# Rotated pairing of the layer-0 additions, column sums of a weight block on TensorE and ScalarE, and an earlier variance in the step

## The chip, the cores and the metric

The kernel runs on one NeuronCore of a Trainium2 chip. The metric is the device time of one execution in microseconds; the lower, the better. The engines are named as in the profile: PE (TensorE, matmuls; PEld its weight loads), DVE (VectorE), ACT (ScalarE), POOL (GpSimd), and SP (SyncE, which here only issues DMAs).

## The reference

Two layers of the same kind are applied to `x` of shape 32 x 384 x 56 x 56: a group normalisation over 32 groups of 12 channels, then a depthwise convolution, then the residual addition.

```python
def reference(x, L0_conv_pe, L0_conv_weight, L0_conv_bias, L1_conv_k):
    # layer 0: 56 taps down the height, circular, position term pe
    def _L0_conv_ref(x, pe, weight, bias):
        xp = x + pe
        x_cat = jnp.concatenate([xp, xp[:, :, :H - 1, :]], axis=2)
        out = lax.conv_general_dilated(x_cat, weight, ..., feature_group_count=C)
        return out + bias[None, :, None, None]
    # layer 1: 3x3, padding 1, depthwise
    def _gn(v, G=32, eps=1e-5):
        g = v.reshape(B_, G, C_ // G, H_, W_)
        m = jnp.mean(g, axis=(2, 3, 4), keepdims=True)
        s = jnp.var(g, axis=(2, 3, 4), keepdims=True)
        return ((g - m) / jnp.sqrt(s + eps)).reshape(v.shape)
    x = x + _L0_conv_ref(_gn(x), L0_conv_pe, L0_conv_weight, L0_conv_bias)
    x = x + _L1_conv_ref(_gn(x), L1_conv_k)
    return x
```

## The kernel before, in words

**Tiling.** A unit is one group of 12 channels and one half of the images (16 of 32), so there are 64 units. A unit lies in SBUF as a tile `X[128, 12, 16, 28]`: the partitions hold the 56 rows of the height twice (even columns of the width in partitions 0 to 63, odd ones in 64 to 127), and partition `ONE` = 56 of each half holds a row of ones. Six such tiles rotate. Each convolution is a matmul with a banded or circular 56 x 56 matrix as the weight, one per channel. Layer 0 takes one matmul per half and channel (`layer0`, line 415). Layer 1 takes three per half and channel: `centre` (line 382), `neighbours` (390) and `far_neighbours` (398); the last two read the other half. Each is 448 columns in f32 (432 for the last), and each appears as two matmul records. `centre` and `layer0` use the two diagonal quadrants of the array, the other two kinds the off-diagonal ones, so that a matmul of the first kind and one of the second run at the same time.

**Phases and steps.** All engines follow one hand-written schedule. Phase `v` has 12 steps `i`. In step `i` of phase `v` PE computes layer 0 of channel `i` of unit `v` and, 30 channels later (`LAG`), layer 1: `neighbours` and `far_neighbours` of one channel and `centre` of the next. In every step PE's order is: neighbours, centre, (sums), far_neighbours, layer0, (sums). Unit `u` of layer 1 therefore begins in step 6 of phase `u + 2`. The small matmuls into the PSUM tile `sums` add up the statistics over the partitions: those of layer 0 of unit `v+1` in step 3, those of layer 1 of unit `v-1` in step 9. They are split in two parts, of which the first (`begin_sums`) stands ahead of `far_neighbours` and the second (`end_sums`) behind `layer0`.

**What DVE does in a phase.** `add_conv1` (line 331, two channels of layer 1, 896 elements) in every even step, after that step's `far_neighbours`; `centre` two steps later waits for it (`x2_done`), since only two PSUM tiles `conv1` rotate. `add_conv0` (line 322) adds layer 0 of two channels (896 elements) in steps 1, 4, 7 and 10, and of one channel (448) in steps 2, 5, 8 and 11; `layer0` three channels later waits for it (`x1_done`). Besides: nine `bn_stats` (line 273; three in step 0, one in step 3, two in step 6, three in step 8), `variance` of layer 0 in step 3 and of layer 1 in step 9, the reciprocals `scale` (line 304) of layer 0 in step 4 and of layer 1 in step 10, `sum_gain` (line 279) in step 5, and in odd phases `sum_w0` (line 284) in step 7.

**Normalising.** From `scale` on, POOL makes `SHIFT` (line 640) and normalises 14 of the 16 images (line 644), first of layer 0 of unit `v+1`, then of layer 1 of unit `v-1`; ACT normalises the other two. The results lie in three rotating tiles `XN`. PE waits for them ahead of a unit's first `layer0` (step 0) and first `centre` (step 6). ACT also makes the other statistics (lines 528 to 532), and from `sums` the negative mean, the mean's square and the deviation (lines 551 to 560), from which `scale` follows.

**Constant rows.** Every second unit has a new weight block `W0[128, 12, 59]`. Row `ONE` of it has to hold, for each channel, the convolution of `pe` plus the bias, and column `OUT` = 57 of it the sum of each row over the outputs, since output row 56 of `layer0` collects the total of a channel. 12 small matmuls (`constant_rows`, line 472; six in step 11 of an even phase, six in step 0 of the next) make the rows, ACT copies them (`copy_rows`, line 577), four DMAs put them into place (`place_rows`, line 208), and DVE adds up the columns (`sum_w0`). The block itself is loaded by SP (`reload_w0`, line 182) in an even phase.

## Time and profile before

| | us |
|---|---|
| median of 3 runs | 1315.28 (1314.0 to 1315.46) |
| the profiled execution, its own time | 1313.22 |
| its span | 1311.4 |
| PE busy | 1267.1 (97%), 14848 matmul records |
| DVE busy | 1141.7 (87%) |
| ACT busy | 1142.6 (87%) |
| POOL busy | 1102.3 (84%) |

The span is the stretch between the first and the last instruction of the profiled execution; 1.8 us of its time lie around it. A busy share is an average over the span. PE's matmuls are pipelined, so 97% does not say that they follow each other as closely as they can: what counts is how far apart the same matmul of two phases starts, and what the later one waited for. That is read from the timelines of single engines, in which each row gives the start, the time taken, the instruction, how many were merged into the row, and in brackets the engine's idle time ahead of it with what ended it. The granted TensorE clock was 0.995 of full speed over the span.

### The profile page before, as it was taken

The numbers are of one execution on the slowest core, as the hardware profiler recorded it, in microseconds if no ns is written. First come the engines' busy times: TensorE is split into PE (matmuls) and PEld (weight loads), VectorE is DVE, ScalarE is ACT, GpSimd is POOL, SyncE is SP. The second block draws the span as 40 slices with busy tenths as digits, with TensorE's granted clock in tenths as the row PEclk, the third lists the DMA queues.
The fourth block names the chain that finished last, engine by engine and source line by source line (L and its number), as shares of the span: only waits on it lengthen the run. The fifth ranks groups of instructions, "written<-read, shape, count | busy, mean of one in ns | idle before, by whom it ended". The sixth has DMA issues, their size and how long they took to land.

```text
span 1311.4 us, 41868 instructions
## 1 busy us (share of the span) xinstructions
PE 1267.1 (97%) x14848; PEld 723.0 (55%) x14848; DVE 1141.7 (87%) x1921; ACT 1142.6 (87%) x4644; POOL 1102.3 (84%) x1910
## 2 busy tenths in 40 slices
PE   3699999999999999999999999999999999999998
PEld 1255555555555555555555555555555555555655
DVE  6778999988899899899988889999988998988853
ACT  4679999999999999999999999999999999999740
POOL 1588988988988999898898998989989899988942
PEclk9899999999999999999999999999999999999999
DMA  9469999999999999999999999999999999998433
GB/s 373 149 226 329 324 314 330 323 332 330 328 318 316 330 331 328 332 328 312 331 324 323 328 332 317 323 329 321 331 332 329 317 325 331 327 329 304 178 149 149
DMA packets 123361, 402.67 MB, mean 307 GB/s; under 512 B 15120, under 2 KB 16656, under 8 KB 123152
## 3 DMA queue, kind: packets, MB, share of 16 engines
q1 hardware_dynamic: 123104, 399.99, 87.4%
q8 instruction: 118, 1.93, 0.6%
q14 instruction: 91, 0.75, 0.2%
q10 hardware_dynamic: 48, 0.01, 0.0%
HBM read 220.85 MB, written 176.16 MB: 303 GB/s over the span
## 4 chain that ended last, share of the span: by engine, by line
PE 92%; POOL 3%; DMA 2%; DVE 1%; issue 1%; SPq 0%; ACT 0%; DVEq 0%; POOLq 0%; ACTq 0%
PE conv L390 26%; PE conv L415 22%; PE conv L382 21%; PE conv L398 20%; POOL XN L644 3%; DMA X<-x 2%; PE sums L472 1%; DVE X L322 1%; PE sums L439 1%; PE sums L450 0%; SPq L178 0%; PE sums L432 0%; DVE ST L273 0%; PE sums L455 0%; PE sums L447 0%
## 5 line engine op out<-in xcount | busy, mean ns | idle before, releaser
L644 POOL TENSOR_SCALAR XN<-X,NEG,SCALE 128x336 f32<-128x336 f32 x1776 | 1078.1, 626 | 22.7 <-PE conv L398 22.3
L390 PE MATMUL conv<-XN,W 64*56 64x448 f32 x3072 | 741.9, 541 | 0.1
L415 PE MATMUL conv<-XN,W 64*57 64x448 f32 x3072 | 722.8, 543 | 11.5 <-POOL XN L644 6.2
L382 PE MATMUL conv<-XN,W 64*56 64x448 f32 x3072 | 720.2, 541 | 3.4 <-POOL XN L644 2.8
L398 PE MATMUL conv<-XN,W 64*56 64x432 f32 x3072 | 714.8, 527 | 0.0
L331 DVE TENSOR_TENSOR X<-conv,X 128x896 f32<-128x896 f32 x384 | 415.1, 1081 | 105.2 <-PE conv L398 101.2
L532 ACT ACTIVATE SKIP<-X 128x336 bf16<-128x336 f32 x1024 | 478.1, 471 | 0.0
L322 DVE TENSOR_TENSOR X<-conv,X 128x896 f32<-128x896 f32 (+1 forms) x512 | 424.0, 829 | 8.0 <-PE conv L415 8.0
L415 PEld LDWEIGHTS conv<-XN,W 64*57 64x57 f32 x3072 | 202.4, 128 | 157.9 <-issue 116.0
L273 DVE BATCH_NORM_STATS2 ST<-X 128x6 f32<-128x336 f32 x593 | 264.4, 490 | 26.9 <-DMA X<-x 26.8
L398 PEld LDWEIGHTS conv<-XN,W 64*56 64x56 f32 x3072 | 234.8, 127 | 92.3 <-issue 50.9
L390 PEld LDWEIGHTS conv<-XN,W 64*56 64x56 f32 x3072 | 219.3, 126 | 95.1 <-PE conv L382 27.6
L382 PEld LDWEIGHTS conv<-XN,W 64*56 64x56 f32 x3072 | 196.1, 126 | 94.1 <-issue 57.2
L528 ACT ACTIVATE SKIP<-X 128x336 bf16<-128x336 f32 x431 | 201.6, 468 | 4.8 <-DMA X<-x 4.8
L529 ACT ACTIVATE SKIP<-X 128x336 bf16<-128x336 f32 x431 | 201.6, 468 | 0.0
L532 ACT ACTIVATION_READ_ACCUMULATOR SKIP<-X 128x1 f32 x1024 | 194.9, 190 | 0.0
L567 ACT ACTIVATE XN<-X,SHIFT,SCALE 128x336 f32<-128x336 f32 x262 | 160.0, 660 | 24.4 <-POOL SHIFT L640 21.6
L640 POOL TENSOR_TENSOR SHIFT<-NEG,SCALE 128x2 f32<-128x2 f32 (+1 forms) x128 | 25.4, 198 | 160.7 <-DVE SCALE L304 150.4
L551 ACT ACTIVATE NEG<-sums 128x16 f32<-128x16 f32 x128 | 23.6, 184 | 82.4 <-PE sums L455 49.1
L529 ACT ACTIVATION_READ_ACCUMULATOR SKIP<-X 128x1 f32 x431 | 80.7, 187 | 0.0
L528 ACT ACTIVATION_READ_ACCUMULATOR SKIP<-X 128x1 f32 x431 | 80.7, 187 | 0.0
L472 PEld LDWEIGHTS sums<-W 64*58 64x58 f32 x768 | 33.0, 132 | 27.0 <-issue 24.7
(40 smaller groups left out, 549.3 us busy)
## 6 DMA issues: line engine op xcount, KB each, us to landing
X<-x SPq DMA_DIRECT2D x384, 448.0 KB, 5.4
out<-X SPq DMA_DIRECT2D x384, 448.0 KB, 4.3
W<-w SPq DMA_DIRECT2D x32, 1008.0 KB, 8.7
W<-w SPq DMA_DIRECT2D x32, 354.0 KB, 6.7
GAIN<-X SPq DMA_DIRECT2D x64, 42.0 KB
W<-ROWS SPq DMA_DIRECT2D x124, 1.3 KB
W<-ROWS ACTq DMA_DIRECT2D x4, 1.3 KB
MARKS<-marks SPq DMA_DIRECT2D x1, 57.5 KB, 1.9
```

Of the source, the lines that this page charges most:

```text
L273: last = nc.vector.bn_stats(ST0[u % 2][:, b].rearrange("p a s -> p (a s)"), X[u % NX][:, :, b, :])
L322: nc.vector.tensor_tensor(x, conv0[:, n % 3 + 1 - channels:n % 3 + 1, 0:N], x, ALU.add).then_inc(x1_done, 1)
L331: nc.vector.tensor_tensor(x, conv1[pair % 2][:, :, 0:N], x, ALU.add).then_inc(x2_done, 1)
L382: nc.tensor.matmul(conv1[q // 2 % 2][LIVE[s], q % 2, 0:N], W1[u // 2 % 2][PART[s], c, 1, :], normalised(1, u)[PART[s], c].rearrange("p b v ...
L390: nc.tensor.matmul(conv1[q // 2 % 2][LIVE[s], q % 2, 0:N], W1[u // 2 % 2][PART[1 - s], c, 2 - 2 * s, :], normalised(1, u)[PART[1 - s], c]. ...
L398: nc.tensor.matmul(bank[:, :, 1 - s:V - s], W1[u // 2 % 2][PART[1 - s], c, 2 * s, :], normalised(1, u)[PART[1 - s], c, :, s:V - 1 + s], st ...
L415: nc.tensor.matmul(conv0[WIDE[s], n % 3, 0:N], W0[u // 2 % 2][PART[s], c, 1:OUT + 1], normalised(0, u)[PART[s], c].rearrange("p b v -> p ( ...
L528: nc.scalar.activation(skip(), x, ACT.Square, accum_out=st[:, b, 0, 0:1])
L529: nc.scalar.activation(skip(), x, ACT.Copy, scale=1.0 / HALF, accum_out=st[:, b, 0, 1:2]).then_inc(act_images, 1)
L532: nc.scalar.activation(skip(), x, ACT.Square, accum_out=ST1[u % 2][:, b:b + 1]).then_inc(act_images, 1)
L567: last = nc.scalar.activation(normalised(l, u)[:, :, b, :], X[u % NX][:, :, b, :], ACT.Identity, bias=SHIFT[l][u % 2][:, at:at + 1], scale ...
L644: last = nc.gpsimd.tensor_scalar(normalised(l, u)[:, :, b, :], X[u % NX][:, :, b, :], negative_mean(l, u)[:, b:b + 1], SCALE[l][u % 2][:, ...
```

## The change

**Pairs of additions.** `add_conv0` adds two channels in steps 2, 5, 8 and 11 and one channel in steps 0, 3, 6 and 9. The condition with which `layer0` waits is turned to match.

**Column sums.** `sum_w0` is gone from DVE. In step 9 of each even phase (and once at the start) PE multiplies the new matrix `COLUMNS` with two columns of the loaded block: four matmuls of 12 columns into free columns of `sums` (`column_sums`). ACT copies the result into column `OUT` of the block (`copy_columns`), ahead of the mean of layer 1 in the same phase, and `constant_rows` waits for that copy. The rows' sums come out of `constant_rows` itself, whose matmuls read columns 1 to 57 in place of 0 to 56. `layer0` waits for the four DMAs of the rows rather than for DVE's sum.

**Variance ahead.** In step 9 the variance of layer 1 stands ahead of the step's addition, and `sum_gain` moves from step 5 to step 7.

```diff
@@ DVE
             def add_conv0(n):
-                channels = 2 if n % 3 == 1 else 1
+                channels = 2 if n % 3 == 2 else 1
@@
-                    if i % 3 > 0 and exists(v):
+                    if i == 9 and exists(v - 1):
+                        variance(1, v - 1)
+                    if i % 3 != 1 and exists(v):
                         add_conv0(n)
@@
-                    if i == 5 and exists(v - 1):
+                    if i == 7 and exists(v - 1):
                         sum_gain(v - 1)
-                    if i == (7 if v > 0 else 1) and rows_group(v - 1) is not None:
-                        sum_w0(rows_group(v - 1))
@@
-                    if i == 9 and exists(v - 1):
-                        variance(1, v - 1)
@@ PE
-                    pe.wait_ge(w0_summed, u // 2 + 1)
+                    pe.wait_ge(rows_placed[u // 2 % 2], 64 * (u // 4 + 1))
                 if n >= 3:
-                    pe.wait_ge(x1_done, n // 3 * 2 - 1 if n % 3 < 2 else n // 3 * 2)
+                    pe.wait_ge(x1_done, n // 3 * 2 - 1 if n % 3 == 0 else n // 3 * 2)
@@
+            def column_sums(g):
+                pe.wait_ge(w0_loaded[g % 2], 16 * (g // 2 + 1))
+                sums_free((1, 2 * g - 3) if exists(2 * g - 3) else (2, g))
+                for s in range(2):
+                    nc.tensor.matmul(sums[WIDE[s], ROWS_END:COLS_END], COLUMNS[PART[s]], W0[g % 2][PART[s], :, 1],
+                                     start=True, stop=False)
+                for s in range(2):
+                    nc.tensor.matmul(sums[WIDE[s], ROWS_END:COLS_END], COLUMNS[PART[s]], W0[g % 2][PART[s], :, 0],
+                                     start=False, stop=True).then_inc(columns_done[s], 1)
@@ constant_rows
-                    pe.wait_ge(w0_loaded[g % 2], 16 * (g // 2 + 1))
+                    pe.wait_ge(columns_copied, g + 1)
@@
+                    if i == 9 and rows_group(v) is not None:
+                        column_sums(rows_group(v))
                     if i == 9 and exists(v - 1):
                         begin_sums(1, v - 1)
@@ ACT
+            def copy_columns(g):
+                for s in range(2):
+                    act.wait_ge(columns_done[s], g + 1)
+                    if exists(2 * g - 3):
+                        act.wait_ge(sums_done[1][s], 2 * g - 2)
+                nc.scalar.activation(W0[g % 2][:, :, OUT], sums[:, ROWS_END:COLS_END], ACT.Copy).then_inc(columns_copied, 1)
@@
+                if v >= EARLY and rows_group(v) is not None:
+                    copy_columns(rows_group(v))
                 if v >= EARLY and exists(v - 1):
                     mean(1, v - 1)
```

In the listings of the program's order a name such as `X0` or `conv1_1` is a tile with its number, `128x896` is the shape written, and the line numbers are those of each kernel's own file (line 331 before is 328 after, 322 is 319, 273 is 275, 296 is 293, 304 is 301, 279 is 281).

DVE in an odd phase, steps 6 to 10, before: `L331` is the addition of layer 1, `L322` that of layer 0, `L304` with `SCALE1` the reciprocal of layer 1.

```order
L331 TENSOR_TENSOR X0<-conv1_1,X0 128x896
L273 BN_STATS ST0_1<-X5 128x6 x2
L322 TENSOR_TENSOR X3<-conv0,X3 128x896
L284 TENSOR_REDUCE W0_1<-W0_1 128x12
L331 TENSOR_TENSOR X1<-conv1_0,X1 128x896
L322 TENSOR_TENSOR X3<-conv0,X3 128x448
L273 BN_STATS ST0_1<-X5 128x6 x3
L296 SCALAR_TENSOR_TENSOR VAR1<-sums,MSQ1 128x16
L331 TENSOR_TENSOR X1<-conv1_1,X1 128x896
L322 TENSOR_TENSOR X3<-conv0,X3 128x896
L304 RECIPROCAL SCALE1_0<-STD1 128x16
```

The same place in the changed kernel, steps 6 to 11.

```order
L328 TENSOR_TENSOR X0<-conv1_1,X0 128x896
L319 TENSOR_TENSOR X3<-conv0,X3 128x448
L275 BN_STATS ST0_1<-X5 128x6 x2
L281 TENSOR_REDUCE NEG0_2<-GAIN 24x16
L328 TENSOR_TENSOR X1<-conv1_0,X1 128x896
L319 TENSOR_TENSOR X3<-conv0,X3 128x896
L275 BN_STATS ST0_1<-X5 128x6 x3
L293 SCALAR_TENSOR_TENSOR VAR1<-sums,MSQ1 128x16
L319 TENSOR_TENSOR X3<-conv0,X3 128x448
L328 TENSOR_TENSOR X1<-conv1_1,X1 128x896
L301 RECIPROCAL SCALE1_0<-STD1 128x16
L319 TENSOR_TENSOR X3<-conv0,X3 128x896
```

Between the layer-1 addition of step 10 and the reciprocal there was an addition of two channels; it now stands behind the reciprocal. Between the layer-1 additions of steps 8 and 10 there was a layer-0 addition of one channel; there are now one of two channels and one of one channel.

PE in an even phase, step 9 from `centre` to `layer0`, before: `L437` and `L439` are `begin_sums` of layer 1.

```order
L382 MATMUL conv1_1<-XN0,W1_1 56x448 x2
L437 MATMUL sums<-NEG0_1,MARKS 57x16
L439 MATMUL sums<-ST1_1,MARKS 57x16 x2
L398 MATMUL conv1_1<-XN0,W1_1 56x16x27 x2
L415 MATMUL conv0<-XN2,W0_0 57x448 x2
```

The same place in the changed kernel: `L461` and `L464` are `column_sums`, `L377`, `L393` and `L410` are `centre`, `far_neighbours` and `layer0`.

```order
L377 MATMUL conv1_1<-XN0,W1_1 56x448 x2
L461 MATMUL sums<-W0_1,MARKS 57x12 x2
L464 MATMUL sums<-W0_1,MARKS 57x12 x2
L432 MATMUL sums<-NEG0_1,MARKS 57x16
L434 MATMUL sums<-ST1_1,MARKS 57x16 x2
L393 MATMUL conv1_1<-XN0,W1_1 56x16x27 x2
L410 MATMUL conv0<-XN2,W0_0 57x448 x2
```

The four column sums stand ahead of `begin_sums` in step 9, two steps ahead of the constant rows that had read the block first.

## Rows read from the trace of the kernel before

**Rows 1.** The page, part 1: busy time of each engine.

```profile
PE 1267.1 (97%) x14848; PEld 723.0 (55%) x14848; DVE 1141.7 (87%) x1921; ACT 1142.6 (87%) x4644; POOL 1102.3 (84%) x1910
```

**Rows 2.** Timeline of POOL around 604 to 645 us.

```profile
604.09 8.49 POOL L644 TENSOR_SCALAR XN<-X,NEG,SCALE 128x336 f32<-128x336 f32 x14
...
623.25 8.49 POOL L644 TENSOR_SCALAR XN<-X,NEG,SCALE 128x336 f32<-128x336 f32 x14
...
633.40 8.49 POOL L644 TENSOR_SCALAR XN<-X,NEG,SCALE 128x336 f32<-128x336 f32 x14 [0.43 <-PE conv L398]
...
642.51 8.49 POOL L644 TENSOR_SCALAR XN<-X,NEG,SCALE 128x336 f32<-128x336 f32 x14
```

**Rows 3.** Timeline of PE, steps 2 to 10 of the phase from 623.02.

```profile
626.09 0.54 PE L415 MATMUL conv<-XN,W 64*57 64x448 f32 x2
...
629.31 0.54 PE L415 MATMUL conv<-XN,W 64*57 64x448 f32 x2
...
629.70 0.53 PE L398 MATMUL conv<-XN,W 64*56 64x432 f32 x2
...
631.80 0.59 PE L382 MATMUL conv<-XN,W 64*56 64x448 f32 x2
...
632.60 0.54 PE L415 MATMUL conv<-XN,W 64*57 64x448 f32 x2
...
635.61 0.54 PE L415 MATMUL conv<-XN,W 64*57 64x448 f32 x1
...
637.24 0.56 PE L415 MATMUL conv<-XN,W 64*57 64x448 f32 x1
...
638.25 0.59 PE L382 MATMUL conv<-XN,W 64*56 64x448 f32 x2
```

**Rows 4.** Timeline of DVE, steps 4 and 8 to 10 of the same phase.

```profile
630.37 1.09 DVE L331 TENSOR_TENSOR X<-conv,X 128x896 f32<-128x896 f32 x1 [0.68 <-PE conv L398]
...
637.13 1.07 DVE L331 TENSOR_TENSOR X<-conv,X 128x896 f32<-128x896 f32 x1
638.12 0.60 DVE L322 TENSOR_TENSOR X<-conv,X 128x448 f32<-128x448 f32 x1
638.65 1.31 DVE L273 BATCH_NORM_STATS2 ST<-X 128x6 f32<-128x336 f32 x3
...
639.97 1.07 DVE L331 TENSOR_TENSOR X<-conv,X 128x896 f32<-128x896 f32 x1
640.96 1.07 DVE L322 TENSOR_TENSOR X<-conv,X 128x896 f32<-128x896 f32 x1
641.96 0.23 DVE L304 RECIPROCAL SCALE<-STD 128x16 f32<-128x16 f32 x1
```

**Rows 5.** Timeline of PE: first `layer0` of phase 4 and of phase 62.

```profile
101.87 0.59 PE L415 MATMUL conv<-XN,W 64*57 64x448 f32 x2
...
1221.19 0.59 PE L415 MATMUL conv<-XN,W 64*57 64x448 f32 x2
```

**Rows 6.** Groups of instructions with their shapes.

```profile
L284 DVE TENSOR_REDUCE W<-W 128x12 f32<-128x684 f32 x32 | 27.0, 845 | 0.0
```

**Rows 7.** Waits: who waited for whom, in total, times, longest.

```profile
ACT NEG L551 <- PE sums L455: 49.1, 61, 6.7
...
DVE ST L273 <- DMA X<-x: 26.8, 28, 6.5
```

**Rows 8.** Timeline of DVE in phase 35, whose load came late.

```profile
707.81 0.51 DVE L273 BATCH_NORM_STATS2 ST<-X 128x6 f32<-128x336 f32 x1 [1.93 <-DMA X<-x]
```

**Rows 9.** Timeline of PE: first `centre` of the kernel.

```profile
70.60 1.00 PE L382 MATMUL conv<-XN,W 64*56 64x448 f32 x2 [2.44 <-POOL XN L644]
```

**Rows 10.** Load of a block `W0`: issue (SP), landings (line 182), PE's step 9.

```profile
648.07 0.55 SPq L182 DMA_DIRECT2D W<-w  x1
...
DMA to landing us min/median/max: 3.2/6.7/11.6
...
656.36 0.18 PE L437 MATMUL sums<-NEG,MARKS 64*57 64x16 f32 x1
```

More of the change, by code:

```diff
@@ L81, in residual_convs @@
         SHIFT = [[sb(f"SHIFT{l}_{k}", [128, ACT_NORM]) for k in range(2)] for l in range(2)]
-        MARKS = sb("MARKS", [128, 2 * OUT + 1])
-        AVG, GAIN_AVG = (MARKS[:, k * OUT:(k + 1) * OUT] for k in range(2))
-        TINY = MARKS[:, 2 * OUT:]
+        MARKS = sb("MARKS", [128, 3 * OUT + 1])
+        AVG, GAIN_AVG, COLUMNS = (MARKS[:, k * OUT:(k + 1) * OUT] for k in range(3))
+        TINY = MARKS[:, 3 * OUT:]
         SKIP = sb("SKIP", [128, 4, CG, V], mybir.dt.bfloat16)
@@ L123, in residual_convs @@
         rows_copied = sem("rows_copied")
-        w0_summed = sem("w0_summed")
+        columns_done = [sem(f"columns_done{s}") for s in range(2)]
+        columns_copied = sem("columns_copied")
         rows_placed = [sem(f"rows_placed{k}") for k in range(2)]
@@ L207, in place_rows @@
                     for row in (ONE, SIDE + ONE):
-                        sp.dma_start(W0[g % 2][row:row + 1, t * PAIRS:(t + 1) * PAIRS, 0:OUT],
+                        sp.dma_start(W0[g % 2][row:row + 1, t * PAIRS:(t + 1) * PAIRS, 1:OUT + 1],
                                      ROWS[t * SIDE + OUT:t * SIDE + OUT + 1]).then_inc(rows_placed[g % 2], 16)
@@ L280, in sum_gain @@
                                         ).then_inc(gain_summed, 1)
-            def sum_w0(g):
-                dve.wait_ge(rows_placed[g % 2], 64 * (g // 2 + 1))
-                nc.vector.tensor_reduce(out=W0[g % 2][:, :, OUT], in_=W0[g % 2][:, :, 0:OUT], axis=mybir.AxisListType.X,
-                                        op=ALU.add).then_inc(w0_summed, 1)
             def variance(l, u):
@@ L471, in constant_rows @@
                         rows, c, at = PART[1 - t if second else t], t * PAIRS + m, CONST + m * OUT
-                        last = nc.tensor.matmul(sums[BOTH[t], at:at + OUT], W0[g % 2][rows, c, 1:OUT + 2], W0[g % 2][rows, c, 0:OUT],
+                        last = nc.tensor.matmul(sums[BOTH[t], at:at + OUT], W0[g % 2][rows, c, 1:OUT + 2], W0[g % 2][rows, c, 1:OUT + 1],
                                                 start=True, stop=True)
@@ L583, in place_rows @@
                     for row in (ONE, SIDE + ONE):
-                        act.dma_start(W0[g % 2][row:row + 1, t * PAIRS:(t + 1) * PAIRS, 0:OUT],
+                        act.dma_start(W0[g % 2][row:row + 1, t * PAIRS:(t + 1) * PAIRS, 1:OUT + 1],
                                       ROWS[t * SIDE + OUT:t * SIDE + OUT + 1]).then_inc(rows_placed[g % 2], 16)
@@ L615, in _ @@
                     statistics(1, v - 1, range(12, 16))
+                if 0 <= v < EARLY and rows_group(v) is not None:
+                    copy_columns(rows_group(v))
                 if v < EARLY and exists(v - 1):
@@ L690 @@
     w1 = w1.reshape(NGROUP, 128, CG, 3, H)
-    marks = np.zeros((2, SIDE, 2 * OUT + 1), x.dtype)
+    marks = np.zeros((2, SIDE, 3 * OUT + 1), x.dtype)
     marks[:, 0:H, 0:H] = -1.0 / (4 * H)
-    marks[0, 0:2 * CG, OUT:2 * OUT] = -1.0 / (4 * H * HALF)
-    marks[0, SIDE // 2, OUT:2 * OUT] = 1.0
-    marks[:, :, 2 * OUT] = EPS
-    marks[:, ONE, 2 * OUT] = 1.0
-    marks = marks.reshape(128, 2 * OUT + 1)
+    marks[0, 0:2 * CG, OUT:OUT + H] = -1.0 / (4 * H * HALF)
+    marks[0, SIDE // 2, OUT:OUT + H] = 1.0
+    marks[:, 0:H, 2 * OUT:2 * OUT + H] = 1.0
+    marks[:, ONE, 2 * OUT + ONE] = H
+    marks[:, :, 3 * OUT] = EPS
+    marks[:, ONE, 3 * OUT] = 1.0
+    marks = marks.reshape(128, 3 * OUT + 1)
     nc = bacc.Bacc("TRN2", target_bir_lowering=False, num_devices=1, dynamic_dma_scratch_size=4096)
```

5 lines of the change are left out of this document (4 added, 1 removed).

## The prediction

> **What bounds the kernel now.** I first read the busy shares. PE is 97% busy against 87% for DVE and ACT and 84% for POOL [rows 1], which says only that PE is near the bound, not what spaces its matmuls. So I read next how long a phase takes and what repeats in it. POOL starts a normalisation of layer 1 at 604.09, 623.25 and 642.51 [rows 2]: two phases take 38.42 us, one 19.21. Over 58 phases the mean is (1221.19 - 101.87) / 58 = 19.30 [rows 5]; the excess of 58 x 0.09 = 5.1 us lies in a few phases with late loads (below).
>
> Then the timeline of PE inside one phase. A step in which nothing is waited for takes (635.61 - 632.60) / 2 = 1.505 us [rows 3], so 12 steps take 18.06. The sums of layer 0 in step 3 add 629.31 - 626.09 - 3.01 = 0.21, those of layer 1 in step 9 add 637.24 - 635.61 - 1.505 = 0.13 [rows 3]: 18.40 without the constant rows. A phase is 0.8 longer than that, so something spaces it. It is a cycle through POOL. POOL's layer-1 tile is done at 623.25 + 8.49 = 631.74 [rows 2] and PE starts the unit's first `centre` at 631.80 [rows 3], 0.06 later. From there PE runs to step 10, whose layer-1 addition starts on DVE at 639.97; DVE then adds a layer-0 pair (640.96) and only at 641.96 makes the reciprocal [rows 4]; POOL starts the next tile at 642.51 [rows 2]. The terms are 8.55 + 8.17 + 1.99 + 0.55 = 19.26, exactly the phase. **The pair of additions ahead of the reciprocal, 641.96 - 640.96 = 1.00, lies on this cycle.**
>
> **Rotation of the pairs and variance ahead.** The pair of step 10 moves behind the reciprocal (step 11). That takes 1.00 off the cycle through POOL. But what stood in steps 9 to 11 must go somewhere: between the layer-1 additions of steps 8 and 10 DVE had one addition (637.13 to 638.12, 0.99), a single one (to 638.65, 0.53), and three `bn_stats` with the variance (to 639.97, 1.32): 2.84 [rows 4]. Now it has the addition 0.99, a pair 1.00, 1.32 and a single 0.53: 3.84. Two steps of PE last 3.01 + 0.13. The addition of step 10 is thus late, and `centre` of the next phase's step 0 waits for it. This is the new cycle, which I add up from that `centre` on:
> - `centre` to its `layer0` after a wait: 632.60 - 631.80 = 0.80 [rows 3];
> - eight steps with the sums of layer 0: 8 x 1.505 + 0.21 = 12.25;
> - `layer0` to the second record of `far_neighbours`: 629.70 - 629.31 = 0.39 [rows 3];
> - from there to DVE's addition: 630.37 - 629.70 = 0.67 [rows 3, 4];
> - the block on DVE: 3.84;
> - start of the addition to the `centre` that waits for it: 638.25 - 637.13 = 1.12 [rows 3, 4].
>
> The sum is 19.07, against 19.21. The ends: below, DVE might start the block earlier or the wait might cost less; then the next bounds rule. One is POOL's other tile, which starts at 633.40 after a wait for PE [rows 2], 4.09 after step 4's `layer0`; with four steps and 0.21 ahead of that and 8.49 + 0.06 behind it, a phase takes at least 18.9. The other is PE itself, 18.40 plus constant rows and column sums (18.7 on average, next paragraph). Above, every 0.1 that the block or a hand-over takes more costs 0.1 per phase. I take 19.07, since each term has a row of the same pair of instructions. The cycle through POOL is no longer last: the reciprocal comes 0.80 + 12.25 + 0.39 + 0.67 + 3.84 + 0.99 = 18.94 after the phase's first `centre`, the tile is done 0.55 + 8.49 later, at 27.98, and PE wants it at step 6 of the next phase, 19.07 + 6 x 1.505 + 0.21 = 28.31: 0.3 to spare. The other waits of `layer0` are as tight as before: a pair in an even step (now 2 and 8, before 4 and 10) follows 0.39 + 0.67 + 0.99 + 1.07 after that step's `layer0`, 3.12 and a hand-over of at least 1.12 - 1.07 = 0.05, where two steps with sums between them last 3.14 or 3.22. So about 0.1 at most, and it lies inside the wait for step 10's addition. `sum_gain` in step 7 must be done before step 9's sums: addition 0.99, single 0.53, two `bn_stats` 0.87 (two thirds of 1.31 [rows 4]) and its own time, at most the column sum's 0.85 [rows 6], end 1.06 + 3.24 = 4.3 after step 6's `layer0`; PE needs it two steps and two matmuls after that, at 4.5. Gain: 58 x 0.14 = **8.1 us**.
>
> **DVE's column sum removed.** 32 times 845 ns, 27.0 us of DVE [rows 6]. It stood ahead of step 8's addition in odd phases and made it late: PE's `centre` of step 10 had to wait until 638.25 [rows 3], 0.25 behind the even step. But PE waited for POOL in the same phase anyway, and two phases take 38.42 with it. Its removal is already in the 3.84 and earns nothing by itself.
>
> **Column sums on PE and ACT.** Added are four matmuls of 12 columns per group. The nearest row is the three of 16 columns in step 9, 0.13; four give 0.17, twice that is the upper end, and the lower is 0, since in the same phase PE has to wait for step 10's addition: 19.07 - 18.40 = 0.67, of which constant rows (by the same measure 6 x 0.043 = 0.26) and column sums use 0.43. I take 0; without that cover it would be 31 x 0.17 = 5.3 us. The Trainium skill ("TensorE: Matmul & The Clock Gate", section on the 56 ns gap) states that matmuls start no closer than about 25 ns; two matmuls of two records each per quadrant would by this estimate cost 0.10. ACT's copy of 12 elements should take no more than DVE's reciprocal of 16, 0.23 [rows 4] (an estimate), and stands ahead of the mean of layer 1, where ACT was idle 49.1 / 61 = 0.8 on average [rows 7]. Behind it are the mean, the square, and on DVE the variance with a single addition queued behind it; the variance now comes up after the longer block, about 4.3 after step 8's `layer0`, and the square is there about 1.6 (a step) + 0.8 (`layer0` and the sums behind it) + 3 x 0.23 = 3.1 after it, so nobody waits. The constant rows wait for the copy two steps later: hidden.
>
> **Loads.** A late `X` tile holds up the `bn_stats` of step 3 and with it step 4's addition: 26.8 us in 28 waits, some at the start [rows 7], and 1.93 in phase 35 [rows 8]. Before, that pushed both `centre` of step 6 and the whole phase: 5.1 us in total. Now a delay up to about 0.5 of PE's diagonal half ends in the wait for step 10's addition, since step 8's addition follows `far_neighbours`, which is not held up. I expect 4 of the 5.1 back. The ends are 0 and 5.
>
> **Start and end.** The kernel's first `centre` waited 2.44 for POOL [rows 9], whose reciprocal stood behind a pair too: 1.0. In the last two phases, without `bn_stats`, the cycle through POOL ends PE's waits in the same way: 1.0 together.
>
> **Sum.** 8.1 + 4 + 2 = 14.1 us off the profiled execution's 1313.2 (span 1311.4 and 1.8 around it), which gives 1299.1. The median of the runs is 2.1 above that execution, so I set the forecast against the median: 1315.3 - 14.1 = **1301.2**, about 1301.
>
> **Rivals.**
> - *Shorter.* The wait for step 10's addition turns out small, and POOL's 18.9 rules. For it: all terms are read at one place. Against it: six terms of rows must be too long by 0.17 together. It gives 58 x 0.4 + 2 = 25 us, about 1290; half of the way, 1295.
> - *Longer.* The block or the hand-overs take 0.1 to 0.18 more, for instance through the pair's wait for `layer0` in step 8 or column sums that aren't covered: 58 x (0 to 0.04) + 6 gives 1307 to 1310. For it: 3.84 of work stands against 3.14 of PE time, with nothing to absorb an extra.
> - *DVE's load counts.* The Trainium skill ("Perfetto Trace Analysis", section on the most-contended engine) advises against judging PE by matmul busy time. As a mechanism here: PE is not the bound, DVE's queue is, and each phase shortens by what DVE loses: 27.0 us [rows 6], 1288. Against it: DVE idles in front of the additions, for 0.68 at 630.37 [rows 4].
> - *Nothing gained.* The late addition of step 10 costs as much as POOL's cycle did (19.2 to 19.3): 1313 to 1318.
> - *Slower: the block comes too late.* PE now needs `W0` in step 9 rather than 11. In the phase shown the load is issued at 648.07, lands 6.7 later in the median, at 654.8, and PE is at step 9's sums at 656.36 [rows 10]: 1.6 to spare, where two steps more were there before. The longest landing is 11.6. Each us beyond 8.3 costs 31 us; it cancels the gain from a mean landing of 8.7 on, and at 9.0 it gives 31 x 0.7 - 14 = 8 slower, 1323.
>
> **Chances.** The forecast (1298 to 1305) 0.55, shorter 0.12, longer 0.20, DVE's load 0.03, nothing gained 0.06, slower 0.04. A measurement of this kernel can tell about 0.2%, 2.6 us, from no change. Faster by more: 0.90; within: 0.06; slower: 0.04. The range 1294 to 1310 takes in the forecast, the nearer half of "shorter" and nearly all of "longer": 0.8.
>
> **What would show it.** Right: POOL's starts of the layer-1 tile lie 19.07 apart in every phase alike; `centre` of step 0 waits for DVE's addition, that of step 6 for nobody; DVE is continuous from step 8's addition to the reciprocal; phases with late loads stick out less. Wrong: `centre` of step 6 still follows POOL by 0.06; PE waits at the column sums for a DMA, or at the constant rows for ACT; the addition of step 10 finds DVE idle (then the phase is below 19.0).

## The result and the profile after

| | before | after |
|---|---|---|
| median of 6 runs each, us | 1315.37 (1314.0 to 1317.44) | 1304.51 (1301.65 to 1307.42) |
| profiled execution, us (span) | 1313.2 (1311.4) | 1307.42 (1305.6) |

The ratio is 0.9919, 95% interval 0.9902 to 0.9935: faster by 10.9 us, where 14.1 was forecast (1301). The profiled execution after is the slowest of the six, so the two traces differ by 5.8 us of span and not by 10.9; each size below says which of the two it explains.

First the same lines as before. The page, part 1 [rows 1]:

```profile
PE 1261.4 (97%) x15104; PEld 751.3 (58%) x15104; DVE 1146.1 (88%) x1889; ACT 1142.8 (88%) x4676; POOL 1096.1 (84%) x1910
```

DVE does 32 instructions fewer and PE 256 more, yet the shares hardly moved. What moved is the order of waits. Timeline of PE after, one odd phase (a phase is 12 channels; odd ones have no column sums), from its first `layer0` to the next one's, with step 8's `layer0` between [rows 3]:

```profile
584.73 0.59 PE L410 MATMUL conv<-XN,W 64*57 64x448 f32 x2
...
597.10 0.57 PE L410 MATMUL conv<-XN,W 64*57 64x448 f32 x2
...
602.98 0.59 PE L377 MATMUL conv<-XN,W 64*56 64x448 f32 x2
...
603.77 0.54 PE L410 MATMUL conv<-XN,W 64*57 64x448 f32 x2
```

Timeline of DVE in the same phase, steps 8 to 10, and the pair of step 11 [rows 4]:

```profile
597.99 1.09 DVE L328 TENSOR_TENSOR X<-conv,X 128x896 f32<-128x896 f32 x1
599.00 1.08 DVE L319 TENSOR_TENSOR X<-conv,X 128x896 f32<-128x896 f32 x1
600.00 1.32 DVE L275 BATCH_NORM_STATS2 ST<-X 128x6 f32<-128x336 f32 x3
601.24 0.16 DVE L293 SCALAR_TENSOR_TENSOR VAR<-sums,MSQ 128x16 f32<-128x16 f32 x1
601.31 0.61 DVE L319 TENSOR_TENSOR X<-conv,X 128x448 f32<-128x448 f32 x1
601.84 1.08 DVE L328 TENSOR_TENSOR X<-conv,X 128x896 f32<-128x896 f32 x1
602.84 0.24 DVE L301 RECIPROCAL SCALE<-STD 128x16 f32<-128x16 f32 x1
603.00 1.03 DVE L319 TENSOR_TENSOR X<-conv,X 128x896 f32<-128x896 f32 x1
```

DVE has no gap from the addition of step 8 to the reciprocal; the block is 601.84 - 597.99 = 3.85 us (forecast 3.84), and `centre` follows the addition of step 10 by 602.98 - 601.84 = 1.14 (forecast 1.12). The phase is 603.77 - 584.73 = 19.04, against 19.07 in the sum.

Timeline of POOL after [rows 2]:

```profile
584.54 8.47 POOL L663 TENSOR_SCALAR XN<-X,NEG,SCALE 128x336 f32<-128x336 f32 x14
...
595.11 8.45 POOL L663 TENSOR_SCALAR XN<-X,NEG,SCALE 128x336 f32<-128x336 f32 x14 [1.19 <-PE conv L393]
603.52 0.21 POOL L659 TENSOR_TENSOR SHIFT<-NEG,SCALE 128x2 f32<-128x2 f32 x1
603.70 8.46 POOL L663 TENSOR_SCALAR XN<-X,NEG,SCALE 128x336 f32<-128x336 f32 x14
...
622.67 8.47 POOL L663 TENSOR_SCALAR XN<-X,NEG,SCALE 128x336 f32<-128x336 f32 x14
```

The layer-1 tile is done at 603.70 + 8.46 = 612.16. `centre` of step 6, which ran 0.06 behind POOL before, now starts at 612.30, right at its place in PE's row (8.53 behind the phase's first `layer0`, and 8.52 to 8.59 in ordinary phases of both kinds). The tile starts with the end of POOL's other tile (595.11 + 8.45 = 603.56) and no longer with the reciprocal (done at 603.08), so it is ready only 0.14 ahead of PE in this phase, hand-over included; the prediction had 0.3 to spare.

The time is bounded in two ways now. Ordinary even phases last 19.09 and odd ones 19.04 (their most frequent lengths from phase 4 to 61, by PE's first `layer0` of each; before 19.26 and 19.16). Even phases hold the column sums and constant rows, and in them PE waits for nobody; the first rows of the sums in one of them, timeline of PE:

```profile
616.07 0.57 PE L410 MATMUL conv<-XN,W 64*57 64x448 f32 x2
...
617.58 0.26 PE L461 MATMUL sums<-W,MARKS 64*57 64x12 f32 x4
617.66 0.28 PE L464 MATMUL sums<-W,MARKS 64*57 64x12 f32 x4
...
617.90 0.56 PE L410 MATMUL conv<-XN,W 64*57 64x448 f32 x1
```

This step takes 617.90 - 616.07 = 1.83; without column sums it took 1.635 [rows 3].

First `layer0` of phases 4 and 62 [rows 5], timeline of PE:

```profile
103.92 0.54 PE L410 MATMUL conv<-XN,W 64*57 64x448 f32 x2
...
1217.89 0.54 PE L410 MATMUL conv<-XN,W 64*57 64x448 f32 x2
```

The mean phase is (1217.89 - 103.92) / 58 = 19.206, 0.14 above 19.065, the mean of an ordinary even and odd phase (38.13 for the two): 8.2 us of excess in phases with late loads, where before had 5.1. The span's balance: ordinary phases 29 x (38.42 - 38.13) = 8.4 less, late loads 3.1 more, start 103.92 - 101.87 = 2.05 more, behind phase 62 (1311.4 - 1221.19) - (1305.6 - 1217.89) = 2.5 less: -5.8.

One late phase, from 622.86; timeline of SP, then DVE, then PE (three views):

```profile
616.05 0.58 SPq L187 DMA_DIRECT2D W<-w  x1
...
622.31 0.51 SPq L180 DMA_DIRECT2D X<-x  x1
```

```profile
630.54 0.51 DVE L275 BATCH_NORM_STATS2 ST<-X 128x6 f32<-128x336 f32 x1 [0.97 <-DMA X<-x]
...
631.25 1.08 DVE L328 TENSOR_TENSOR X<-conv,X 128x896 f32<-128x896 f32 x1
```

```profile
632.48 0.59 PE L377 MATMUL conv<-XN,W 64*56 64x448 f32 x2 [0.17 <-DVE X L328]
632.49 0.57 PE L393 MATMUL conv<-XN,W 64*56 64x432 f32 x2
```

The last part of `X` is issued at 622.31 and lands 8.2 us later, with a `W1` load issued 6.3 us ahead of it; in the even phase before, without one, the same part took 4.5. So nearly all late phases are odd ones. The single `bn_stats` of step 3 waits for it, the addition of step 4 stands behind that, `centre` of step 6 behind the addition, and `far_neighbours` (L393), which waits for nothing of its own and comes next in PE's order, starts right behind the `centre`.

How much DVE waited for `X` in phases 4 to 61, before and after (total us, times, longest):

```profile
DVE ST L273 <- DMA X<-x: 19.2, 26, 1.9
...
DVE ST L275 <- DMA X<-x: 12.0, 16, 1.3
```

DVE waited less after the change (12.0 us for 19.2), and yet the phases grew by more (8.2 for 5.1). Ahead of the addition of step 4 DVE had 0.68 idle before [rows 4]; after, it has 0.18 (shown with e5 below), because the pair now stands in step 2 and a single addition in step 3. A wait in step 3 is taken up only as far as that idle time goes.

### The profile page after: what moved, and what is told of

It reads as the page before. It is cut to its first block, busy times and chain, and to the rows that moved or that the text cites. A ratio compares the mean times of both kernels' runs of the same rounds, so it can differ in the third digit from the quotient of the medians.

```text
span 1305.6 us, 42473 instructions
## 1 busy us (share of the span) xinstructions
PE 1261.4 (97%) x15104; PEld 751.3 (58%) x15104; DVE 1146.1 (88%) x1889; ACT 1142.8 (88%) x4676; POOL 1096.1 (84%) x1910
## 4 chain that ended last, share of the span: by engine, by line
PE 88%; DMA 5%; DVE 4%; issue 1%; ACT 1%; SPq 1%; POOL 0%; DVEq 0%; POOLq 0%
PE conv L385 24%; PE conv L410 20%; PE conv L393 20%; PE conv L377 20%; DMA X<-x 4%; DVE ST L275 1%; DVE X L328 1%; DVE X L319 1%; PE sums L477 1%; DMA W<-w 1%; ACT SKIP L539 1%; SPq L180 0%; PE sums L427 0%; PE sums L445 0%; PE sums L425 0%
## 5 line engine op out<-in xcount | busy, mean ns | idle before, releaser
L410 PE MATMUL conv<-XN,W 64*57 64x448 f32 x3072 | 727.9, 544 | 11.6 <-POOL XN L663 6.1
L377 PE MATMUL conv<-XN,W 64*56 64x448 f32 x3072 | 724.2, 540 | 2.5 <-DVE X L328 1.9
L393 PE MATMUL conv<-XN,W 64*56 64x432 f32 x3072 | 715.5, 527 | 0.0
L319 DVE TENSOR_TENSOR X<-conv,X 128x448 f32<-128x448 f32 (+1 forms) x512 | 429.6, 847 | 28.2 <-PE conv L410 21.1
L385 PEld LDWEIGHTS conv<-XN,W 64*56 64x56 f32 x3072 | 231.8, 127 | 115.2 <-issue 26.9
L393 PEld LDWEIGHTS conv<-XN,W 64*56 64x56 f32 x3072 | 233.1, 126 | 100.3 <-issue 25.3
L410 PEld LDWEIGHTS conv<-XN,W 64*57 64x57 f32 x3072 | 211.5, 129 | 108.9 <-issue 74.6
L377 PEld LDWEIGHTS conv<-XN,W 64*56 64x56 f32 x3072 | 201.3, 126 | 81.9 <-issue 56.9
L545 ACT ACTIVATE ST<-ST 128x18 f32<-128x18 f32 (+1 forms) x64 | 15.0, 235 | 38.3 <-DVE ST L275 38.3
```

The lines of the kernel that those rows point to most:

```text
L319: nc.vector.tensor_tensor(x, conv0[:, n % 3 + 1 - channels:n % 3 + 1, 0:N], x, ALU.add).then_inc(x1_done, 1)
L377: nc.tensor.matmul(conv1[q // 2 % 2][LIVE[s], q % 2, 0:N], W1[u // 2 % 2][PART[s], c, 1, :], normalised(1, u)[PART[s], c].rearrange("p b v ...
L385: nc.tensor.matmul(conv1[q // 2 % 2][LIVE[s], q % 2, 0:N], W1[u // 2 % 2][PART[1 - s], c, 2 - 2 * s, :], normalised(1, u)[PART[1 - s], c]. ...
L393: nc.tensor.matmul(bank[:, :, 1 - s:V - s], W1[u // 2 % 2][PART[1 - s], c, 2 * s, :], normalised(1, u)[PART[1 - s], c, :, s:V - 1 + s], st ...
L410: nc.tensor.matmul(conv0[WIDE[s], n % 3, 0:N], W0[u // 2 % 2][PART[s], c, 1:OUT + 1], normalised(0, u)[PART[s], c].rearrange("p b v -> p ( ...
```

## The experiments

The table has the median time, the ordinary length of even and odd phases (as above, us), and the excess over them in phases 4 to 61 of the one profiled execution, which I count as late loads (58 x the mean phase, less 29 x the sum of the two). The last column is the ratio to executions of the kernel before that ran beside that kernel, with its interval; the medians of those executions are 1313.9 to 1316.2. e3, e3b and e7 leave out work that the output needs.

| kernel | us | even | odd | excess | ratio |
|---|---|---|---|---|---|
| before | 1315.4 | 19.26 | 19.16 | 5.1 | |
| after | 1304.5 | 19.09 | 19.04 | 8.2 | 0.9919 (0.9902 to 0.9935) |
| e1 pairs only | 1318.4 | 18.97 | 19.65 | 7.3 | 1.0012 (0.9994 to 1.003) |
| e2 columns only | 1317.7 | 19.48 | 19.04 | 3.2 | 1.0013 (0.9993 to 1.0034) |
| e3 after, no `W1` loads | 1298.9 | 19.11 | 19.04 | 0.9 | 0.9861 (0.9821 to 0.9901) |
| e3b before, no `W1` loads | 1309.4 | 19.26 | 19.16 | 0.2 | 0.9948 (0.993 to 0.9966) |
| e4 statistic in step 4 | 1300.1 | 19.11 | 19.04 | 2.1 | 0.9872 (0.9833 to 0.9912) |
| e5 short block | 1311.4 | 19.39 | 18.94 | 5.5 | 0.9965 (0.9946 to 0.9983) |
| e6 long block | 1320.8 | 19.38 | 19.38 | 1.6 | 1.0038 (1.002 to 1.0056) |
| e7 short, no columns | 1308.2 | 19.18 | 18.93 | 11 | 0.9948 (0.9932 to 0.9964) |
| e8 early in step 5 | 1300.5 | 19.09 | 19.04 | 3.8 | 0.9901 (0.9873 to 0.9929) |
| e9 variance behind | 1306.7 | 19.17 | 19.04 | 5.7 | 0.9931 (0.9908 to 0.9954) |
| e10 combined | 1298.6 | 19.17 | 18.95 | 3.9 | 0.9883 (0.986 to 0.9906) |
| e11 statistic in step 10 | 1295.9 | 19.18 | 18.88 | 0.8 | 0.9872 (0.9849 to 0.9895) |

**e1 and e2: each half alone.** e1 is the kernel before with

```
-                channels = 2 if n % 3 == 1 else 1
+                channels = 2 if n % 3 == 2 else 1
...
+                    if i == 9 and exists(v - 1):
+                        variance(1, v - 1)
```

the matching waits in `layer0`, and `sum_gain` in step 7. e2 is the changed kernel with these lines as before.

> The kernel before with the rotated pairs, sum_gain in step 7 and the variance ahead; the column sum stays on DVE (step 7 of odd phases), no column sums on PE. If the new spacing is the DVE block from step 8's addition to step 10's, DVE's column sum (0.78) now stands straight ahead of that block in odd phases and nothing absorbs it: odd phases 19.04 + 0.7 = 19.7, even phases 19.05, mean with late loads about 19.5, time 1315 to 1320. If the rotation alone carries the gain (column sum free on DVE, as I costed it at nothing), both parities stay near 19.05 and the time is about 1304. If DVE's load counted, it would equal the kernel before, 1315, with both parities near 19.2.

> The changed kernel with the pairs, sum_gain and the variance back in their old places: column sums on PE and ACT only. If the cycle through POOL (pair of additions ahead of the reciprocal of layer 1) still spaces the phases: odd 19.1 to 19.16, even 19.26 plus the 0.2 that the column sums took on PE in step 9, 19.4 to 19.46; mean 19.3, time 1314 to 1318, centre of step 6 right behind POOL. If DVE's load counted: 27 us less, 1288. If the column sums were most of the gain: about 1305.

Both came in at 1318, as expected: neither half gains. In e1's odd phases (timeline of DVE) the old column sum pushes the whole block:

```profile
639.68 0.84 DVE L284 TENSOR_REDUCE W<-W 128x12 f32<-128x684 f32 x1
640.45 1.07 DVE L331 TENSOR_TENSOR X<-conv,X 128x896 f32<-128x896 f32 x1
...
644.28 1.07 DVE L331 TENSOR_TENSOR X<-conv,X 128x896 f32<-128x896 f32 x1
```

The block itself is 644.28 - 640.45 = 3.83 again, but its start is late, and the odd phase is 19.65 instead of 19.04. Taken off DVE alone (e2), the sum gives nothing, as POOL's cycle still rules (`centre` of step 6 starts 0.05 behind POOL's tile in phases of both kinds), and with the new matmuls the even phases grow (19.26 to 19.48). The gain is in the combination.

**e3 and e3b: what late loads cost.** Both leave out the `W1` reloads and PE's waits for them, so that layer 1 of later groups uses old weights:

```
-                if u % 2 == 1 and u // 2 + 2 < NGROUP:
-                    for s in range(2):
-                        sp.wait_ge(conv1_done[s], CG * (u + 1))
-                    load_w1(u // 2 + 2)
```

> The changed kernel without the loads of W1 from the third block on (30 loads of 1008 KB left out, PE does not wait for them; layer 1 of later groups uses old weights). If the late X tiles of odd phases come from the W1 load that is in flight ahead of them, the last X part lands 4 to 5 us after its issue in odd phases too, no phase is longer than 19.1, and the profiled span is 1305.6 - 8.2 = 1297 to 1298 (median some 1298). If they come from something else (issue order on SP, stores), 8 to 13 odd phases stay 0.5 to 1.0 longer and the time stays at 1303 to 1305.

> The kernel before without the W1 loads from the third block on; the layer-1 weights are then old ones and the output isn't the reference's. It shows what late parts of X cost in the order of before. My reading of the trace of before was 5.1 us over phases 4 to 61: theory A expects 1315.4 - 5 = 1310 us and a mean phase of 19.21 instead of 19.30. The changed kernel without the same loads came down by 5.6 us (1304.5 to 1298.9), so if the change had made late loads costlier in the end, this run would come down by less than that; a rival in which the loads cost the same on both sides expects 1309.8.

The excess goes to 0.9 and 0.2, so it was `X` in the queue with `W1`. The times fell by 5.6 us after and by 6.0 before (6.9 against the 1316.2 of the executions of before beside it), as theory A had them, but what part of that is late phases stays open. The first of the omitted loads would be issued at 116.2 us, behind the start of phase 4, and yet phase 4 began 2.75 earlier in e3 (101.17) than in after and 1.27 later in e3b (103.14) than in before: the start differs by that much between executions of the same program. If the starts of the profiled executions are taken off the medians, late loads cost about 3 us after and 7 to 8 before; the two profiled executions alone say 8.2 and 5.1. They are single draws: three with the load order of after have 8.2, 3.8 (e8) and 5.7 (e9).

**e4: the waiting instruction moved out of the way.** Step 3's `bn_stats` goes behind step 4's reciprocal:

```
-                    if i == 3 and exists(v + 2):
-                        statistics(v + 2, 0)
...
                         normalise_early(0, v + 1)
+                    if i == 4 and exists(v + 2):
+                        statistics(v + 2, 0)
```

> The changed kernel with the one bn_stats of step 3 (the first that needs the X tile of unit v+2) moved behind the reciprocal of step 4, where DVE had been idle before the pair of step 5. X is then needed at 8.4 after the phase's start instead of 6.5, and it landed by 8.0 at the latest. If the late loads act only through this wait: all odd phases 19.04, mean 19.07, median time 1297 to 1299. If the DMA queues themselves are the limit, the wait moves elsewhere (ACT's first statistics, stores) and the time stays at 1303 to 1305.

1300.1, with the odd phases unchanged, the even ones 0.02 longer and the excess down to 2.1; in the profiled execution the start has 1.8 us as well (phase 4 begins at 102.14), which by e3 can be chance. All four executions are faster than all six of after. DVE's waits for `X`, 12.0 us in phases 4 to 61 after, are gone from the trace of e4. The load order was not touched; what costs is what is queued behind the wait. In e10, which has the same edit, 3.9 of excess are left, so other effects of the loads remain.

**e5 and e6: the block shorter and longer by one `bn_stats`.**

```
-STAT_PARTS = (0, 1, 3, 6, 9)
+STAT_PARTS = (0, 2, 4, 6, 9)    e5
+STAT_PARTS = (0, 1, 3, 7, 9)    e6
```

> The changed kernel with one of VectorE's image statistics moved from step 8 to step 3, so that the work between its additions of steps 8 and 10 is one BATCH_NORM_STATS2 shorter (three take 1.24 us from start to start there, so 0.41 each). Theory A (the odd phases of the changed kernel, 19.04 us, are set by this block; the even ones, 19.09, by TensorE's own row with the four column sums in it): the odd phases fall to the level of TensorE's row without column sums, 19.09 - 0.19 = 18.90, the even ones stay at 19.09; 29 x 0.14 = 4 us, so some 1300.5 us if the late loads stay as they are (1299 to 1303). Rival B (TensorE's row sets both kinds of phase, VectorE only follows): both stay within 0.03, the time is that of the changed kernel, 1304.5. Rival C (VectorE's block sets both): both fall by 0.2 to 0.4, 1290 to 1297.

> The changed kernel with one image statistic moved from step 0 to step 8: the work between VectorE's additions of steps 8 and 10 is 0.41 us longer, VectorE's sum of work is the same. Theory A (this block closes the cycle that sets the odd phases, and lies 0.05 under TensorE's row in the even ones): odd phases 19.04 + 0.41 = 19.45, even ones 19.41 to 19.46, together 29 x (0.41 + 0.36) = 22 us more, some 1326 us. Rival B (TensorE's row sets both, with slack on VectorE): under half of that in both kinds, below 1315.

e6 bears theory A out: +0.34 in odd and +0.29 in even phases for 0.41 of DVE work, though DVE's load is the same. The time rose by 16 us rather than 22: the ordinary phases give 29 x (0.34 + 0.29) = 18, and with DVE's block last the excess of the profiled execution shrank to 1.6, so late loads are absorbed in part. In e5 the odd phases fell to 18.94, near the 18.90 expected, but not by the mechanism expected: PE's own row is not last there, as `layer0` of the next phase starts 0.06 behind POOL's layer-0 tile (606.17 and 597.62 + 8.49 = 606.11), POOL's bound as in e11 below. The even phases rose by 0.30. The statistic had gone to step 3; timeline of DVE in e5:

```profile
612.66 0.91 DVE L275 BATCH_NORM_STATS2 ST<-X 128x6 f32<-128x336 f32 x2
...
613.77 1.08 DVE L328 TENSOR_TENSOR X<-conv,X 128x896 f32<-128x896 f32 x1
```

and in the changed kernel, where one statistic stands there and the addition still waits for PE:

```profile
611.06 1.09 DVE L328 TENSOR_TENSOR X<-conv,X 128x896 f32<-128x896 f32 x1 [0.18 <-PE conv L393]
```

DVE had 0.18 to spare ahead of step 4's addition, and I had put 0.41 there. I had looked at the block, not at the place to which its work went.

**e7: the column sums' own price,** on e5's short block:

```
+                if g >= 2:
+                    return
```

> The short block of the run before it, and besides TensorE's column sums only for the first two groups; the later constant rows are computed from old column sums, so the output is not the reference's. It shows what the small matmuls cost once VectorE's block doesn't cover them. Theory A (TensorE's row sets the even phases, and the four matmuls of 16 columns take 0.19 us of it): even phases 19.09 - 0.19 = 18.90, like the odd ones; 29 x 0.19 = 5.5 us under the short block alone, some 1295 us. Rival B (the matmuls hide, as my sum had them): even phases as in the run with the short block alone, and the same time within 1 us.

The level was off by e5's mistake, but the difference answers: even phases 19.39 to 19.18, 0.21 for the four small matmuls (of 12 columns, not 16), so they don't hide where PE waits for nothing behind them. (Time: 3.2 us less than e5, with more excess.)

**e8: the start.** Units 0 and 1 have five normalising operations on DVE as well. In the changed kernel (timeline of DVE, then PE):

```profile
33.29 2.68 DVE L308 TENSOR_SCALAR XN<-X,NEG,SCALE 128x336 f32<-128x336 f32 x5
35.90 1.60 DVE L319 TENSOR_TENSOR X<-conv,X 128x896 f32<-128x896 f32 x2
```

```profile
37.02 1.00 PE L410 MATMUL conv<-XN,W 64*57 64x448 f32 x2 [3.82 <-DVE X L319]
```

They stand ahead of the addition of step 5, which the rotation made a pair that PE waits for. Another thing lengthens the start here. From 36 to 40 us, behind this wait, the granted clock was 0.50 (the lower level, 1.2 GHz), and eight records of `layer0` took 3.24 us from 37.02 on. In e3 PE waited 3.83 at the same place, the clock stayed at 1.00 (2.4 GHz), and the eight took 1.72:

```profile
36.73 1.72 PE L406 MATMUL conv<-XN,W 64*57 64x448 f32 x8 [3.83 <-DVE X L315]
```

Phase 0 took 19.03 in after and 17.52 in e3, with the same instructions, and 16.81 before. The edit:

```
                         scale(0, v + 1)
+                    if i == 5 and exists(v + 1):
                         normalise_early(0, v + 1)
```

> The changed kernel with VectorE's five early normalising operations (units 0 and 1 alone have them) behind the pair addition of step 5 and no longer ahead of it. In the changed kernel phase 0 took 19.03 us (16.81 before), and its layer-0 matmuls of channel 7 began at 37.02, 4.8 us behind those of channel 6. Theory A (the pair addition of step 5 stands behind the early normalising, and since the pair is one that releases channels 7 and 8, TensorE waits there): phase 0 goes back by about 2 us, and the first layer-0 matmul of phase 4 comes at about 102 instead of 103.9, so some 1302.5 us. Rival B (the start is set by the transfers or by ScalarE's statistics, which were late already): phase 0 or 1 takes the time back, phase 4 begins at 103.5 or later, 1304.5 us.

Timeline of PE in e8, the same wait and the first `layer0` of phase 4:

```profile
34.03 1.72 PE L411 MATMUL conv<-XN,W 64*57 64x448 f32 x8 [1.05 <-DVE X L319]
...
100.69 0.54 PE L411 MATMUL conv<-XN,W 64*57 64x448 f32 x2
```

Phase 4 begins 3.2 us earlier than in after (0.5 earlier than in e3), and the median is 4.0 lower, or 3.1 when each is taken against the executions of before beside it. Ordinary phases are unchanged. So the pair's place costs at the start, and the 3.2 are that wait and the lower clock together.

**e9: the variance behind the addition of step 9 again.**

```
-                    if i == 9 and exists(v - 1):
-                        variance(1, v - 1)
                     if i % 3 != 1 and exists(v):
                         add_conv0(n)
+                    if i == 9 and exists(v - 1):
+                        variance(1, v - 1)
```

> The changed kernel with layer 1's variance again behind the single addition of step 9, the third part of the change undone. My sum gave this part nothing of its own: VectorE does the same work between the additions of steps 8 and 10 in either order, so the addition of step 10 comes at the same time. Theory A: even and odd phases as in the changed kernel (19.09 and 19.04), the same time within 1.5 us, and the layer-0 matmul of step 10, which waits for the addition of step 9, finds it 0.15 us earlier, and was not late before. Rival B (the variance is late for ScalarE's deviation, and so for the reciprocal and the first centre matmul): phases 0.05 to 0.15 longer, 1307 to 1313 us.

Odd phases stayed, even ones rose by 0.085, 2.5 us in all. The times alone (1306.7 and 1304.5, intervals overlapping) don't tell that from nothing; the phases do. Neither theory had the cause: the reciprocal comes when it came. In e9 (DVE, then PE) the constant rows of step 11 follow the variance at once,

```profile
736.30 0.16 DVE L293 SCALAR_TENSOR_TENSOR VAR<-sums,MSQ 128x16 f32<-128x16 f32 x1
```

```profile
736.61 0.37 PE L477 MATMUL sums<-W 64*58 64x57 f32 x6
```

17.27 behind the phase's first `layer0` (719.34); in the changed kernel they start 620.94 - 603.77 = 17.17 behind it, with the variance done 0.5 earlier. In the program `sums_free` makes them wait for the variance, since both use `sums`.

**e10 and e11: a better version.** e10 is e4 and e8 together, with `STAT_PARTS = (0, 1, 4, 6, 9)`. e11 has `(0, 1, 3, 5, 6, 9)` instead, whose new fourth part stands behind the reciprocal of step 10:

```
+                    if i == 10 and exists(v + 2):
+                        statistics(v + 2, 3)
```

> The changed kernel with what the runs so far point to: VectorE's statistic of step 3 behind the reciprocal of step 4, one statistic moved from step 8 to step 6 (there VectorE has 0.5 us idle ahead of its addition of step 8), and the early normalising behind the pair addition of step 5. Theory A (the odd phases are set by the work between the additions of steps 8 and 10; the step-3 statistic was what made the short block of an earlier run slower; TensorE's own rows are 19.09 in even phases and, from the longer-block run with its waits taken off, 18.55 in odd ones): even phases stay at 19.09, odd ones fall to 19.04 - 0.41 = 18.63, and the start gives 2 us: 1300.1 - 29 x 0.41 - 2 = 1286 us; with late loads growing again as odd phases shorten, up to 1292. Rival B (another cycle, through GpSimd and ScalarE, is close behind): odd phases between 18.85 and 19.0, 1293 to 1298 us. Rival C (the fuller step 6 makes VectorE's addition of step 8 late): even phases grow by 0.1 to 0.3 and the time is that of the run with the step-3 statistic moved, 1298 to 1302.

> As the combined kernel of the run before it, but the statistic that leaves step 8 goes behind the reciprocal of step 10 (there VectorE has 0.33 to 0.5 us idle ahead of its pair addition) and not into step 6, where the gain's sum fills what I had read as idle: in the combined kernel VectorE ran without a pause from the addition of step 6 to that of step 10, 6.72 us against 6.80, so that cycle was the same length as before. Theory A (the work between the additions of steps 8 and 10 sets the odd phases, and now truly loses 0.41 us): odd phases 18.55 (TensorE's own row) to 18.7, even ones 19.09 to 19.12, mean with late loads 18.9 to 18.95; against the combined kernel (odd 18.95, even 19.17) 29 x (0.3 + 0.07) = 11 us less, 1288 us, and up to 1292 with more late loads. Rival B (the pair addition of step 11, 0.05 to 0.1 us late behind the statistic, or the first centre matmul behind GpSimd, holds the phases): odd phases 18.8 to 19.0 and 1294 to 1299 us.

e10's view of DVE shows why it fell short (1298.6, not 1286):

```profile
610.35 1.32 DVE L275 BATCH_NORM_STATS2 ST<-X 128x6 f32<-128x336 f32 x3
611.58 0.59 DVE L281 TENSOR_REDUCE NEG<-GAIN 24x16 f32<-24x448 f32 x1
612.10 1.07 DVE L328 TENSOR_TENSOR X<-conv,X 128x896 f32<-128x896 f32 x1
```

There was no idle 0.5 in step 6 to 7: the gain's sum stands in it. e11 is the fastest kernel, 1295.9, 18 us under the executions of before beside it (1313.9), but its odd phases stop at 18.88, not at 18.6. Its timelines of POOL and of PE name the next bound:

```profile
625.79 8.44 POOL L666 TENSOR_SCALAR XN<-X,NEG,SCALE 128x336 f32<-128x336 f32 x14 [1.19 <-PE conv L396]
634.20 0.19 POOL L662 TENSOR_TENSOR SHIFT<-NEG,SCALE 128x2 f32<-128x2 f32 x1
```

```profile
634.29 0.59 PE L413 MATMUL conv<-XN,W 64*57 64x448 f32 x2
```

POOL's layer-0 tile starts once PE has freed its buffer, is done at 634.23, and the next phase's first `layer0` follows 0.06 later. That is the cycle that the prediction had put at 18.9 as the lower end. Its even phases take 19.18, 0.09 more than those of after: there `centre` of step 6 is again 0.05 behind POOL's layer-1 tile (642.87 and 634.38 + 8.44 = 642.82), which makes 0.04 of it; the rest stays open.

## Why the prediction was right, and where not

- **The cycle before** (19.26 through POOL, with the pair ahead of the reciprocal): right. `centre` of step 6 starts at its place in PE's row now, and e2, which keeps the old pairs, keeps the old bound. The slack of that `centre` was put at 0.3 and is 0.14 with the hand-over in the even phase shown, as POOL's tile starts 603.70 - 602.84 = 0.86 behind the reciprocal and not 0.55.
- **The new cycle, 19.07:** right in odd phases. By the rows above its terms are 0.79 (`centre` to `layer0`), 597.10 - 584.73 = 12.37 (was 12.25), 597.99 - 597.10 = 0.89 to DVE's addition (was 1.06), 3.85 and 1.14, in sum 19.04; two misses, 0.12 and -0.17, nearly cancel. e6 shows that DVE's block is what closes it. Even phases are bounded by PE's row instead, at 19.09 (below). Gain 8.4 us for 8.1.
- **DVE's column sum "earns nothing by itself":** true in the old order (e2), and too short: in the new order it would cost 0.6 in every odd phase (e1), 18 us in all and twice the gain. The block of 3.84 in my sum had it left out without saying that the gain hangs on that.
- **Column sums on PE at 0:** near in the time, by luck. PE's row was mis-sized in three terms. The column sums take 0.20 (1.83 - 1.635) where the prediction had 0.17. For comparison it gave 0.10, an estimate from the floor of about 25 ns between starts in the Trainium skill ("TensorE: Matmul & The Clock Gate", section on the 56 ns gap); the measured 0.20 lies above that floor and is twice the estimate. The constant rows were priced as six matmuls at 0.043, but there are twelve (two parts of six), which by the same measure is 0.52; measured are 0.48: step 10 takes 1.825 instead of 1.503, the three steps behind it 0.09, 0.05 and 0.02 more, and the last two of these, 0.07, fall into the odd phase. And the row of 18.40 without both is 18.48: at least 0.06 more between `layer0` of steps 5 and 6 in every run, even where POOL is done 0.4 earlier (its cause stays open), and 0.03 behind step 9's `layer0`, where the second part of the sums stands. So PE's row of an even phase is 18.48 + 0.20 + 0.32 + 0.09 = 19.09 and not 18.83, the cover of 0.24 was gone, and the two bounds, 19.04 and 19.09, came close by chance: 0.05 x 29 = 1.5 us was lost.
- **Variance ahead, "nobody waits":** missed the constant rows, which wait for it (e9). It is worth 2.5 us.
- **Loads, 4 of 5.1 back:** not borne out. The absorption by step 10's wait exists (e6, 1.6 of excess), but in the phase from 622.86 `centre` of step 6 was 1.03 late (632.48 - 622.86 = 9.62, where 593.32 - 584.73 = 8.59 is ordinary) and the phase 0.67 longer, so that 0.36 was absorbed of what I had put at 0.5; and a late `centre` of step 6 held `far_neighbours` too, which I had taken to be free of it. What the prediction left out is the slack ahead of step 4's addition, which the change itself took, 0.68 to 0.18. In the old order 19.2 us of waits for `X` became 5.1 of excess (e2: 18.8 became 3.2), in the new one 12.0 became 8.2 (e8: 7.5 became 3.8, e9: 7.8 became 5.7). That the lost slack is the reason is read from these rows; no run tests it alone. A wait costs more in the new order, but there was less waiting. How much the loads gave back in all stays open.
- **Start, 1.0 gained:** the gain named is there, and a loss was left out. Phase 2, which holds the kernel's first `centre`, took 20.88 before and 19.31 after (19.08 in e3). Part of that is the shorter wait (2.44 before, 1.30 in e3); the rest goes with the clock, which was 0.50 from 71 to 74 us before, behind that wait, and 1.00 there in e3. But I had moved the pair behind the reciprocal everywhere and not asked what else stands between them in the first two units: the early normalising, which makes PE wait 3.8 us in phase 0. From `layer0` of channel 6 to that of channel 9 it is 5.64 before, 6.50 in e3 and 8.16 in after; the last two differ in the granted clock. So phase 4 began 2.05 later than before in the two executions profiled, and in e3, with the start of after, 0.7 earlier; the sign of the sum depends on the execution.
- **End, 1.0:** mis-sized, 2.5 measured (90.2 us behind the start of phase 62 before, 87.7 after; 90.6 and 88.2 in e3b and e3).
- **Rivals.** "Slower", `W0` too late: no, behind 117.7 us no wait stands ahead of a column sum on PE. "DVE's load counts": no, e6 slows the kernel by 16 us at equal load, while e1 shows that the same 0.84 us costs much or nothing by where it stands. "Shorter": POOL's 18.9 did not rule here, but it does in e11.

Balance by medians: of the 10.9 us measured, ordinary phases give 8.4 and the end 2.5. That leaves nothing for loads and start together, where 5.0 was forecast; these two terms are the steps that missed, and one profiled execution each does not divide them (start -2.05 and loads 2.0 with the starts of the two profiled executions). The total is nearer to the forecast than its parts are: the end gave 1.5 more than it was put at, and that is luck.

## What to carry to other kernels

When a cycle is cut, write out PE's own row and the work between two additions for each kind of phase, and do the same for the place that takes the moved work; here a slack of 0.18 (e5) and 0.5 of idle time that other work filled (e10) decided. Ask of every instruction that waits for a transfer what is queued behind it: moving one statistic by a step removed all of DVE's waits for `X` and 6 us of excess from the profiled execution (e4). Ask also which idle time the change itself fills, as it may be what absorbed such waits. Look at the first units apart, where special work stands between instructions that are adjacent later.
